# Block transfers cut into 112 and 13 partitions, and destination places spread by TensorE, in a four-layer graph network

**Profiler page.** One profiled execution on the slowest core, in us unless ns is written; L12 is line 12 of the kernel. 1 busy time (PEld: TensorE's weight loads), 2 busy tenths in 40 slices (PEclk: granted clock), 3 DMA queues, 4 the chain that ended last, 5 costly groups with the idle time before them and its releaser, 6 DMA issues. The chain is left out here.

```text
span 2508.7 us, 19387 instructions
## 1 busy us (share of the span) xinstructions
PE 1118.0 (45%) x4862; PEld 802.8 (32%) x4862; DVE 1420.4 (57%) x3644; ACT 455.4 (18%) x952; POOL 1437.0 (57%) x1447
## 2 busy tenths in 40 slices
PE   5597778787557249999930000000024111111105
PEld 4486667666334135556620000000013000000004
DVE  4397777676999932222236666666665444434342
ACT  3022222221011101111110000000014333333331
POOL 2577777776246040010057777777743777777774
PEclk9799999999766559999965555555557555555557
DMA  4697777775887720000036666666643666666663
GB/s 126 195 285 237 240 230 228 236 234 152 279 265 253 248 62 3 13 14 9 9 93 209 209 209 208 209 208 209 208 133 119 206 213 208 211 211 209 211 208 127
DMA packets 204961, 447.51 MB, mean 178 GB/s; under 512 B 38899, under 2 KB 114564, under 8 KB 204850
## 3 DMA queue, kind: packets, MB, share of 16 engines
q1 hardware_dynamic: 136107, 263.40, 29.4%
q0 software_dynamic: 67936, 182.02, 27.1%
q10 hardware_dynamic: 806, 0.87, 0.1%
HBM read 276.43 MB, written 169.68 MB: 178 GB/s over the span
## 5 line engine op out<-in xcount | busy, mean ns | idle before, releaser
L390 POOL DMA_INDIRECT msg_rows<-message_source_table,source x416 | 402.8, 968 | 193.7 <-issue 178.6
L1733 POOL DMA_INDIRECT att_rows<-att_table,lane_source x416 | 419.8, 1009 | 126.8 <-issue 126.8
L1754 POOL DMA_INDIRECT att_rows<-message_source_table,lane_source x416 | 393.5, 946 | 158.2 <-issue 126.4
L492 PE MATMUL msg_ps_sum<-msg_by_edge,msg_rows 128*128 128x128 f32 x1664 | 225.3, 293 | 97.7 <-DVE aggT L603 96.0
L492 PEld LDWEIGHTS msg_ps_sum<-msg_by_edge,msg_rows 128*128 128x128 f32 x1664 | 210.9, 204 | 129.3 <-issue 128.3
L1837 PE MATMUL late_ps<-ident,att_largest 128*4 128x128 f32 x1 | 0.4, 374 | 551.6 <-DVE att_largest L1963 551.6
L1885 PE MATMUL late_ps<-w_selfT,hT 128*125 128x256 f32 x100 | 49.7, 649 | 403.6 <-DVE x L2122 403.6
L480 PE MATMUL msg_ps_window<-msg_window,msg_by_node 128*128 128x256 f32 x832 | 206.4, 394 | 21.3 <-issue 21.3
L1309 POOL DMA_INDIRECT att_terms<-aggT,first_edge x25 | 29.5, 1180 | 323.9 <-ACT aggT L1433 323.9
L2115 DVE SCALAR_TENSOR_TENSOR att_rows<-att_rows,lane_line,late_ps_share 128x256 f32<-128x256 f32 x208 | 99.9, 480 | 173.8 <-ACT late_ps_share L1817 164.6
L1985 DVE SCALAR_TENSOR_TENSOR aggT<-aggT,lane_carry,att_rows 128x260 f32<-128x260 f32 x388 | 190.3, 490 | 13.6
(11 more groups left out here) (320 smaller groups left out, 2265.5 us busy)
## 6 DMA issues: line engine op xcount, KB each, us to landing
att_states<-aggT SPq DMA_DIRECT2D x104, 528.0 KB
msg_window<-message_window_table SPq DMA_DIRECT2D x416, 128.0 KB
best_states<-att_rows SPq DMA_DIRECT2D x104, 512.0 KB
attr_states<-attr_work SPq DMA_DIRECT2D x26, 768.0 KB
attr_states<-aggT SPq DMA_DIRECT2D x26, 768.0 KB
attr_work<-in_edge_attr SPq DMA_DIRECT2D x36, 384.0 KB
msg_line<-place_line SPq DMA_DIRECT2D x52, 256.0 KB
msg_rows<-message_source_table,source POOLq DMA_INDIRECT x416, 3.7
```

The source lines that it names most:

```text
L390: nc.gpsimd.indirect_dma_start(rows[:, s, t, :], None, self.source_table, bass.IndirectOffsetOnAxis(ap=self.source[:, at:at + 1], axis=0)) ...
L492: last = nc.tensor.matmul(ps_sum[s % 2][:, t, k, :], rows[:, s, t, k * P:(k + 1) * P], by_edge[:, s % BUFS, t, :], start=True, stop=True)
L1733: nc.gpsimd.indirect_dma_start(rows[:, t % ring, :], None, self.attention_table, bass.IndirectOffsetOnAxis(ap=self.lane_source[:, t:t + 1] ...
L1754: nc.gpsimd.indirect_dma_start(best_rows[:, g % SLOTS, t, :], None, self.source_table, bass.IndirectOffsetOnAxis(ap=self.lane_source[:, g ...
```

**Timings so far.**

- time, median of 3 runs: 2512.22 us (2509.89 to 2512.85)
- the profiled execution, its own time: 2510.97 us
- its span in the trace: 2508.7 us
- mean granted TensorE clock: 0.702 of full speed
- busy: TensorE, VectorE, ScalarE, GpSimd: 1118.0, 1420.4, 455.4, 1437.0 us

**Reference program.**

```python
h = jnp.maximum(_layernorm(x, axis=-1), 0.0)
row, col = edge_index                      # source, destination
msg_in = jnp.concatenate([h[row], h[col]], axis=-1)
messages = jax.nn.relu(msg_in @ W_msg + b_msg)
aggregated = jax.ops.segment_sum(messages, col, num_segments=n)
# then: update MLP (layer 0), edge attributes + MLP (1), attention (2), weighted max pool (3)
```

**Modification.** Every transfer of a block of 125 node rows (loads of x, stores of the source table, window table, attention table, pooled source table and output) becomes two, of partitions 0 to 111 and 112 to 124. `place_line` and `line` are gone: TensorE spreads the places of a group from SBUF into the PSUM bank of the window product, and VectorE compares them there. VectorE's order in a step changes with it.

```diff
+EVEN = NT // 16 * 16
+SHARES = (slice(0, EVEN), slice(EVEN, NT))
...
-        self.place_line = nc.dram_tensor("place_line", [T * P], BF16).ap()
...
-            line = self.sb("msg_line", [P, BUFS, GE], BF16, ctx)
+            rel16 = self.sb("msg_rel16", [RT, RQ, P], BF16, ctx)
+            ident16 = self.sb("msg_ident16", [RT, RT], BF16, ctx)
...
-                        sp.dma_start(self.x[:, of.start:of.stop, :], a["x"][of.start * NT:of.stop * NT, :].rearrange(
-                            "(b p) d -> p b d", p=NT)).then_inc(x_in[c], 16)
+                        rows_of_x = a["x"][of.start * NT:of.stop * NT, :].rearrange("(b p) d -> p b d", p=NT)
+                        for share in SHARES:
+                            sp.dma_start(self.x[share, of.start:of.stop, :], rows_of_x[share, :, :]
+                                         ).then_inc(x_in[c], 16)
...
-                        if b == edges_at:
-                            sp.wait_ge(chain, lines_made)
-                            sp.dma_start(self.place_line.rearrange("(q r c) -> r q c", r=RT, c=P), rel16
-                                         ).then_inc(lines_out, 16)
                         sp.wait_ge(copied, b + 1)
-                        sp.dma_start(self.source_table[b * NT:(b + 1) * NT, :], by_source[:, b, :]
-                                     ).then_inc(sources_out, 16)
-
-                    def fetch_line(i, s):
-                        if s % PAIR == 0:
-                            sp.wait_ge(ev["nodes_hot"], self.freed(i, s + PAIR - 1, BUFS))
-                            self.fetch_line(sp, line, self.place_line, i, s)
+                        self.store_block(sp, self.source_table, b, by_source[:, b, :], sources_out)
...
                     for b in range(NB):
                         sp.wait_ge(biased, b + 1)
-                        sp.dma_start(self.window_table[b * NT:(b + 1) * NT, :], by_window[:, b, :]
-                                     ).then_inc(windows_out, 16)
-                    sp.wait_ge(windows_out, 16 * NB)
+                        self.store_block(sp, self.window_table, b, by_window[:, b, :], windows_out)
+                    sp.wait_ge(windows_out, 32 * NB)
...
+                    def spread_places(i, s):
+
+                        pe.wait_ge(ev["added"], self.freed(i, s, 2))
+                        for t in range(TG):
+                            q, r = divmod((i * SLOTS + s) * TG + t, RT)
+                            last = nc.tensor.matmul(
+                                banks_window[s % 2][:, t * P:(t + 1) * P], ident16[:, r:r + 1].to_broadcast([RT, P]),
+                                rel16[:, q, :], start=True, stop=True)
+                        last.then_inc(ev["spread"], 1)
+
                     def expand(i, s):
 
                         pe.wait_ge(ev["nodes_hot"], self.ready(i, s))
                         pe.wait_ge(*self.landed(self.window_in, i, s, TG))
-                        pe.wait_ge(ev["added"], self.freed(i, s, 2))
...
-                    pipelined(pe, [(gather_sums, 1), (expand, 4)])
+                    pe.wait_ge(biased, NB)
+                    pe.wait_ge(edges_kept, 3)
+                    pipelined(pe, [(gather_sums, 1), (spread_places, 5), (expand, 4)])
...
                     def by_nodes(i, s):
 
-                        dve.wait_ge(*self.landed(self.line_in, i, s, groups=PAIR))
-                        nc.vector.tensor_scalar(by_node[:, s % BUFS, :], line[:, s % BUFS, :],
+                        dve.wait_ge(ev["spread"], self.ready(i, s))
+                        nc.vector.tensor_scalar(by_node[:, s % BUFS, :], banks_window[s % 2][:, 0:GE],
                                                 self.partition[:, 0:1], None, ALU.is_equal).then_inc(ev["nodes_hot"], 1)
...
-                    pipelined(dve, [(acc[0], 0), (by_nodes, 5), (acc[1], 0), (hot[0], 4), (hot[1], 4), (acc[2], 0),
-                                    (add, 3), (acc[3], 0)])
+                    pipelined(dve, [(acc[0], 0), (add, 3), (acc[1], 0), (hot[0], 4), (hot[1], 4), (acc[2], 0),
+                                    (by_nodes, 5), (acc[3], 0)])
...
+    def store_block(self, engine, table, b, rows, stored):
+
+        for share in SHARES:
+            engine.dma_start(table[b * NT + share.start:b * NT + share.stop, :], rows[share, :]).then_inc(stored, 16)
...
-                        sp.dma_start(self.attention_table[b * NT:(b + 1) * NT, :], out[:, b % ring, :]
-                                     ).then_inc(stores[b % ring], 16)
+                        self.store_block(sp, self.attention_table, b, out[:, b % ring, :], stores[b % ring])
...
-                        sp.dma_start(self.source_table[b * NT:(b + 1) * NT, :], self.h[:, b, :]).then_inc(stores, 16)
+                        self.store_block(sp, self.source_table, b, self.h[:, b, :], stores)
...
-                        sp.dma_start(self.out[b * NT:(b + 1) * NT, :], self.x[:, b, :]).then_inc(out_stores, 16)
+                        self.store_block(sp, self.out, b, self.x[:, b, :], out_stores)
```

More of the change, by code:

```diff
@@ L248, in message_pass @@
         x_in = self.index_in + self.line_in[0:1]
-        self.before.update((sem.name, 16) for sem in x_in)
+        self.before.update((sem.name, 32) for sem in x_in)
         steps_made, root, rstd, made, turned, kept = self.norm_events
@@ L255, in message_pass @@
         edges_at = lines_made + 1
-        ev = dict(zip(("nodes_hot", "edges_hot", "expanded", "added", "weighed", "summed"), self.events(
-            "nodes_hot", "edges_hot", "expanded", "added", "weighed", "summed")))
+        ev = dict(zip(("nodes_hot", "edges_hot", "expanded", "added", "weighed", "summed", "spread"),
+                      self.events("nodes_hot", "edges_hot", "expanded", "added", "weighed", "summed", "spread")))
         tile_added = self.events(*(f"tile_added{t}" for t in range(TG)))
@@ L274, in cut @@
                     at += size
-            edge_tiles = list(cut(window_space, [RQ * P] * 5 + [RQ * P // 2, 2 * 2 * D, D]))
+            edge_tiles = list(cut(window_space, [RQ * P] * 5 + [2 * 2 * D, D]))
             src_rows, dst_rows, src_f, dst_f, rel = (
@@ L278, in message_pass @@
             src_rows, dst_rows = src_rows.bitcast(I32), dst_rows.bitcast(I32)
-            rel16 = edge_tiles[5][0:RT, :].bitcast(BF16).rearrange("r (q c) -> r q c", q=RQ)
-            w = edge_tiles[6].rearrange("p (k n) -> p k n", k=2)
-            bias = edge_tiles[7][0:NT, :]
+            w = edge_tiles[5].rearrange("p (k n) -> p k n", k=2)
+            bias = edge_tiles[6][0:NT, :]
             lane_tiles = list(cut(node_space, [1 + LANE, 1 + LANE, LANE, LANE, P, 1, 1, 1, 1, 1, 2 * NB, NB, NB, NB]))
@@ L329, in _ @@
                     for b in range(NB):
-                        if b == edges_at:
-                            sp.wait_ge(chain, lines_made)
-                            sp.dma_start(self.place_line.rearrange("(q r c) -> r q c", r=RT, c=P), rel16
-                                         ).then_inc(lines_out, 16)
                         sp.wait_ge(copied, b + 1)
-                        sp.dma_start(self.source_table[b * NT:(b + 1) * NT, :], by_source[:, b, :]
-                                     ).then_inc(sources_out, 16)
-                    def fetch_line(i, s):
-                        if s % PAIR == 0:
-                            sp.wait_ge(ev["nodes_hot"], self.freed(i, s + PAIR - 1, BUFS))
-                            self.fetch_line(sp, line, self.place_line, i, s)
+                        self.store_block(sp, self.source_table, b, by_source[:, b, :], sources_out)
                     def fetch_window(i, s):
-                        if i > 0 or s >= BUFS:
-                            fetch_line(i, s)
                         sp.wait_ge(ev["expanded"], self.freed(i, s, BUFS))
@@ L350, in _ @@
                     sp_bases = []
-                    sp.wait_ge(lines_out, 16 * (len(first_nodes) + 1))
-                    for s in range(BUFS):
-                        fetch_line(0, s)
+                    sp.wait_ge(lines_out, 16 * len(first_nodes))
                     for b in range(NB):
                         sp.wait_ge(biased, b + 1)
-                        sp.dma_start(self.window_table[b * NT:(b + 1) * NT, :], by_window[:, b, :]
-                                     ).then_inc(windows_out, 16)
-                    sp.wait_ge(windows_out, 16 * NB)
+                        self.store_block(sp, self.window_table, b, by_window[:, b, :], windows_out)
+                    sp.wait_ge(windows_out, 32 * NB)
                     sp.wait_ge(tail_out, 16)
@@ L383, in _ @@
                     pool.wait_ge(edges_kept, 1)
-                    pool.wait_ge(sources_out, 16 * NB)
+                    pool.wait_ge(sources_out, 32 * NB)
                     def gather(i, s):
@@ L423, in _ @@
                 def _(pe):
-                    self.start_events(pe, [ev["expanded"], ev["summed"]])
```

(35 more changed lines are left out.)

**Effect.** Run time went down by 1.1%.

The changed kernel takes 2483.81 us (median of 4 runs, 2481.01 to 2485.11) beside 2511.05 us of the kernel before (2509.0 to 2512.85): 0.989 of it, 95% interval 0.9873 to 0.9907, so 27 us less. The profiled execution took 2483.7 us, its span is 2481.4 us.

The account below looks back on a forecast made before the run. GpSimd's 416 row gathers were taken to bound the kernel through the message loop. About 7 us (x), 3.5 (source table), 13 (slots) and 7 (later stages) sum to 30 to 31 us saved: 2481 us, range 2465 to 2500.

Parts of the forecast that it names:

- over twice the rate: Block transfers, cut into 112 and 13 partitions, were expected to run at over twice their rate; window-table stores showed 102 GB/s.
- GpSimd's gathers set the time of the message loop: Up to the message loop's end: 416 gathers at 0.97 us plus about 0.3 us issue give 528 us, some 15 us idle.
- The feared way to slower: Message loop: shared PSUM banks serialize add, spread, compare, expand; 0.4 us past GpSimd's step costs 42 us, about 2523 us; slower: 0.07.
- The first gather, 10.5 us sooner: Start of kernel: x about 7 us earlier and the source table landing 3.5 us sooner both move the first gather.
- 13 of 15 us of idle slots: Message loop: the window table lands close behind its additions, so gathers don't run out of slots, saving 13 of 15 us.
- Later stages, 7 us: Stages ending on a store landing (attention table, pooled source table, output) give about 7 us together, estimated from a 7.7 us wait.
- No gain and no loss by the spread: Message loop: TensorE's spread removes place_line and its broadcast loads, which GpSimd did not wait for; no gain or loss expected.
- VectorE's slower compare: Message loop: comparing 512 elements out of PSUM takes some 0.6 us, about 0.1 more; VectorE stays below nine tenths busy.
- The sum: Whole kernel: the gains at the start, in the slots and in later stages add up to 30 to 31 us.

**Why the prediction was right, point by point.**

**The cause.** The kernel is 27 us faster because every transfer of a block of 125 partitions ran at about 100 GB/s and its parts of 112 and 13 run wide: while x was loaded, from 2 to 5 us, the DMA engines were busy 0.30 of the time at 97 GB/s and are now busy all of it at 256. The forecast of over twice the rate is met. The cut alone gives 2482.86 us where both parts of the change give 2483.81 and the kernel before 2511.05; the spread by TensorE alone gives 2507.78, not to be told from 2510.23 of the kernel before on the same chip. The prediction said so of both. That it is the width and not the number of transfers was shown by a cut into 113 and 12 partitions: 2977.34 us, with x loaded at 24 GB/s and a DMA share (busy share of the 16 DMA engines) of 0.07, one engine of 16, where the kernel before shows 0.34 and 106 GB/s with 125 partitions.

**GpSimd's gathers set the time of the message loop.** Right: from 200 to 400 us GpSimd waits only for its own issue before, after, and even with the spread done twice (2483.93 us). So only the first gather, gaps for want of slots and the length of a gather count. The feared way to slower, the chain of add, spread, compare and expand longer than GpSimd's step, did not come: where nothing else is waited for, that chain takes 3.5 us a step, beside GpSimd's 5.03.

**The first gather, 10.5 us sooner (7 by x, 3.5 by the source table's landing).** Too large, the one step with a wrong reading in it: it came 5.6 us sooner, 68.0 to 62.4. x gave 4.1 of them (the last source store is issued at 57.1, not 61.2 us) and the landing 1.5 (from that issue to the gather it is 5.3 us, not 6.8). x did land early, and VectorE's waits for it, 10.0 us for the first part and 3.9 for the second, became 2.1 in all. But the long one was worth next to nothing: TensorE's first work came 0.3 us sooner, since a VectorE operation on five elements then took 7.09 us, to the end of GpSimd's clearing of aggT, and W_msg and b_msg landed only at 16.8 us. The 4 us came from the short one, at the second part, for which TensorE had stood still (its next products at 23.9 us, now 19.1). Where the clearing was moved and b_msg not waited for, the operation took 0.22 us, and VectorE then waited until 14.7 us for an index load and TensorE until 16.55 for W_msg. With x alone whole again the first gather started at 65.6 us and the time was 2487.89 us, 4 us more. The step that failed was to take a wait in the profile as the gain, without asking which wait ends next.

**13 of 15 us of idle slots.** The reason was right: the window table now lands close behind its additions, the first window is fetched 6.7 us after the last of them and not 17.1. With the additions themselves 6.9 us earlier that makes the 17.4 us by which the windows come sooner (108.5 to 91.1). But of the wait only 8.5 us went, 15.1 to 6.6, because the first gather had moved up too, and because with the spread the first steps of the loop follow one another: 17.8 us from the first fetch to GpSimd's resuming, where it is 14.9 with the cut alone, whose wait was 3.1 us. In the trace of a kernel that differs only behind 1810 us the wait was 9.3 us and the first gather at 61.2, with the last gather at the same time (591.6 beside 591.8 us): how the 14 us are shared between these two terms is known to some 3 us only. The window stores alone made whole again cost 10 us (2494.15), the largest term.

**Later stages, 7 us.** 8.3 in the trace: 2.4 up to the pooled table's first gather (its last landing went from 6.64 to 1.54 us, but the issues of twice as many stores now stand before it), 5.5 in the tail, the rest small differences. Of the 5.5, 2.9 are the last output landing (5.3 us from VectorE's last operation to the end before, 2.4 after); where the others arise was not traced. The tail is 63.9 to 64.2 us in the three kernels with whole output stores and 58.3 to 59.7 in the ten others with a cut into 112 and 13. Whole again, the pooled table and the output cost 9 us (2492.96). The attention table's share can't be seen: the stretch before its gathers was 0.8 us longer, and it ranges from 671.9 to 678.4 us among the kernels that store that table in the same parts.

**No gain and no loss by the spread.** Right in the sum, partly by luck. The gathers became shorter by 12 ns in the mean, 5.0 us in 416, unforeseen: the median stayed (947 and 946 ns), but those of 0.99 us or more fell from 86 to 33. Why is open: with the broadcast loads cut to a sixteenth the mean was 963 ns, between 967 with them and 956 with the spread. The wait for slots, 3.5 us longer with the spread, took most of it back. As argued, VectorE's slower compare cost nothing: out of PSUM it takes 0.74 us (0.6 was forecast, and it was 0.49), and VectorE is busy 158 of 200 us in the loop, where it was busy 146.

**The sum.** 10.5, 13 and 7 us were forecast; 5.6, 8.5, 8.3 and the unforeseen 5.0 came, 27.3 with rounding. The misses at the start and in the slots, 9.4 us together, and the unforeseen 5.0 of the gathers and 1.3 of the later stages offset each other in part: that the total is better than its terms is luck.

**The next limit** is, by the traces, the window table. With the source rows in another buffer, so that window rows needn't wait for their stores, windows are fetched at 83.4 us, the wait for slots is 2.2 us, the last gather starts at 587.6 and not 591.8, and the time is 2477.08 us (0.9865 of before, 0.9843 to 0.9887; the changed kernel's interval is 0.9873 to 0.9907, so the gain is likely and not shown). Moving only the first gather up, to 59.4 us, brought nothing that can be told (2480.97 us, 0.9889): the windows came only 1.9 us sooner, and these were lost because TensorE's second window product ran at half the clock, 3.73 us and not 1.95.

**What to carry to other kernels.**

Cut a transfer whose partition count divides badly into a part that is a multiple of 16 and a rest, and look at the DMA share while only that transfer runs: 0.34 or 0.07 on a queue that is waited for is the sign. Only the cuts 112 and 13 and 113 and 12 were run here. Price an earlier arrival by the wait that ends next, not by the wait it takes away: here 11.8 us of waiting for x went and some 4 us came through, from the shorter of two waits. Before a term of a few microseconds is read off one trace, look at another kernel's trace in which that stage is the same: here the first gather differs by up to 1.7 us between such traces and the wait for slots by 2.7. And a loop that is paced by one engine is shortened only at its start, in its gaps and in the pacing instruction itself.

**What the hardware showed that was not expected.**

A VectorE tensor_scalar on 125x5 elements, SBUF to SBUF, took 7.09 us beside GpSimd's memset and 0.22 us without it; it ended 0.03 us after the memset. So it did in all ten kernels in which it came before that end: begun at 7.7 to 8.3, 13.18 or 14.15 us, it took 6.57 to 7.12, 1.65 or 0.71 us and ended 0.02 to 0.03 us after the memset. In eight of them it had begun about a microsecond before the memset, while GpSimd issued loads; where the memset was moved it ended at 8.44 us, just when GpSimd had issued those of W_msg. So the issuing may hold it too; that was not tested. In the kernel before, VectorE's statistics of x overlapped the end of the same memset and ran at their usual length:

```profile
13.36 1.74 DVE L662 BATCH_NORM_STATS2 stats<-x 125x6 f32<-125x256 f32 x5 [9.96 <-DMA x<-in_x]
```

So not every VectorE operation is held. The Trainium skill, GPSIMD Engine Reference, section Specifications, says that GpSimd shares its SBUF interfaces with VectorE, with contention for VectorE instructions in a two-port mode or with two inputs in SBUF. The 7.09 us agree with such a contention; in which mode the operation ran, no trace here shows.

Another: moving a cut by one partition, from 112 to 113, costs 494 us.
